# Loading the weights of two stages within the stages in front of them

**Profile.** The page is one execution under the profiler, slowest core; times in us unless marked ns, Lnnn a source line. Parts: engine busy times, 40 slices in busy tenths (PEclk is TensorE's granted clock), DMA queues, the critical chain, the costliest instruction groups (busy, mean ns, idle before and its releaser), DMA issues. The chain is left out here.

```text
span 2970.8 us, 36719 instructions
## 1 busy us (share of the span) xinstructions
PE 2498.8 (84%) x12104; PEld 1115.6 (38%) x12104; DVE 2245.7 (76%) x3054; ACT 1831.1 (62%) x3278; POOL 790.4 (27%) x525
## 2 busy tenths in 40 slices
PE   7666966668999889999967899999899999897885
PEld 2222322225777437776321223322432343233332
DVE  6999699977887448886348998799789979960335
ACT  5334543337888459886442876787688668864453
POOL 3668256765444025442030010001000000000121
PEclk7779977888999989999986999999999999998998
DMA  2223032320000000000010010001000100001000
GB/s 82 99 85 113 9 115 71 106 80 1 2 1 2 31 7 2 1 2 1 0 33 36 26 39 17 28 14 39 18 33 9 39 17 34 8 2 50 0 14 14
DMA packets 28835, 95.18 MB, mean 32 GB/s; under 512 B 5588, under 2 KB 6720, under 8 KB 26048
## 3 DMA queue, kind: packets, MB, share of 16 engines
q1 hardware_dynamic: 28080, 90.81, 8.9%
q10 hardware_dynamic: 576, 2.10, 0.2%
HBM read 81.49 MB, written 11.40 MB: 31 GB/s over the span
## 5 line engine op out<-in xcount | busy, mean ns | idle before, releaser
L1666 ACT ACTIVATE d_PT<-d_ps 128x512 f32<-128x512 f32 x1024 | 569.7, 595 | 188.2 <-PE d_ps L1604 182.6
L1879 DVE TENSOR_REDUCE d_mx<-d_ps 128x1 f32<-128x1024 f32 x512 | 609.0, 1218 | 55.6 <-PE d_ps L1554 51.2
L1604 PE MATMUL d_ps<-d_QS,d_KS 128*128 128x512 bf16 x1024 | 371.5, 387 | 58.7 <-ACT d_PT L1666 42.7
L222 PE MATMUL m_ps<-m_hC,m_ident 128*128 128x512 f32 x512 | 302.0, 724 | 108.8 <-POOL m_hC L216 99.9
L414 ACT ACTIVATE m_ps<-m_dt,m_neg_a 128x512 f32<-128x512 f32 x256 | 176.5, 691 | 324.0 <-DVE m_hs L568 211.4
L1554 PE MATMUL d_ps<-d_KS,d_QS 96*128 96x512 bf16 x1024 | 327.6, 403 | 44.2 <-DVE d_mx L1879 17.8
L1615 PE MATMUL d_ps<-d_PT,d_Vd 128*9 128x512 f32 x2048 | 271.4, 602 | 0.7 <-ACT d_PT L1666 0.7
L216 POOL TENSOR_TENSOR m_hC<-m_hs,m_Cs 128x1024 f32<-128x1024 f32 x86 | 211.1, 2459 | 192.8 <-DVE m_hs L568 183.9
L1604 PEld LDWEIGHTS d_ps<-d_QS,d_KS 128*128 128x128 bf16 x1024 | 93.8, 97 | 390.8 <-ACT d_PT L1666 330.1
L824 POOL TENSOR_TENSOR l_t<-l_t 128x512 f32<-128x512 f32 x128 | 162.8, 1272 | 214.6 <-DVE l_t L1167 214.6
L222 PEld LDWEIGHTS m_ps<-m_hC,m_ident 128*128 128x128 f32 x512 | 106.3, 223 | 275.9 <-POOL m_hC L216 175.7
(11 more groups left out here) (318 smaller groups left out, 4825.6 us busy)
## 6 DMA issues: line engine op xcount, KB each, us to landing
m_Cs<-m_scratch_c SPq DMA_DIRECT2D x64, 512.0 KB, 3.8
m_xpad<-m_scratch_b SPq DMA_DIRECT2D x32, 512.0 KB, 4.8
d_KS<-d_scratch_qk SPq DMA_DIRECT2D x16, 576.0 KB
d_QS<-d_scratch_qk SPq DMA_DIRECT2D x48, 192.0 KB
d_scratch_qk<-d_shared SPq DMA_DIRECT2D x24, 256.0 KB, 3.4
xT<-in_xT SPq DMA_DIRECT2D x4, 512.0 KB, 3.7
l_tab<-in_l_tables SPq DMA_DIRECT2D x2, 1024.0 KB, 4.9
summed<-d_shared ACTq DMA_DIRECT2D x4, 512.0 KB, 2.6
```

Source lines behind the costliest of these rows:

```text
L222: mm = pe.matmul(out[:, c * HALF:(c + 1) * HALF], lhsT, rhs(c), start=start, stop=stop)
L1604: pe.matmul(ps[:, e % 2], KS[:, h, kb * P:(kb + 1) * P], QS[:, h, c * HALF:(c + 1) * HALF], start=True, stop=True).then_inc(st_mm, 1)
L1666: act.activation(PT[:, n % 2, e // 2, e % 2 * HALF:(e % 2 + 1) * HALF], ps[:, e % 2], ACT.Exp).then_inc(exp_a, 1)
L1879: dve.tensor_reduce(mx[:, k:k + 1], slot(*job), AX_X, ALU.max).then_inc(empties(*job), 1)
```

**Old kernel.**

| what | us |
|---|---|
| median of three runs | 2975.46 (2974.59 to 2978.57) |
| profiled execution: time / span | 2972.58 / 2970.8 |
| granted PE clock, share of full | 0.932 |
| busy PE / DVE / ACT / POOL | 2498.8 / 2245.7 / 1831.1 / 790.4 |
| last operation of the local stage (DVE) ends | 1521.67 |
| first operation of the dense stage (POOL) starts | 1521.96 |
| PE's first projection in the dense stage starts | 1532.07 |
| ACT's first sparse tile starts | 1548.80 |
| issue of the final stage's four loads of the sums, in all | 12.56 |

**Task.**

```python
# L1_attn: heads of 8 features, 16 heads; one sequence b at a time
scores = jnp.einsum('bhqd,bhkd->bhqk', q, k) / math.sqrt(dh)
attn = jax.nn.softmax(scores, axis=-1)
dense_output = (attn @ v, heads side by side) @ out_proj_w.T + out_proj_b
aw = jax.nn.softmax(jnp.einsum('bqr,bkr->bqk', Q, K) / math.sqrt(R), axis=-1)
topv, topi = jax.lax.top_k(aw, kk)          # the largest 20% of a row
sparse_output = (aw kept at topi, divided by its row sum) @ V
sig = jax.nn.sigmoid(lam)
x = _layernorm(src + sig * dense_output + (1.0 - sig) * sparse_output, ln1_g, ln1_b)
ff = jax.nn.relu(x @ ff1_w.T + ff1_b) @ ff2_w.T + ff2_b
x = _layernorm(src + _layernorm(x + ff, ln2_g, ln2_b))
# L1_ffn: h = relu(x W_fc)^2, y = h W_proj, 5 spiking steps on y; residual and norm
```

**Modification.** The five weights of the dense stage and the parameters of the final stage are loaded by SP at the end of its program in the local stage. Four weights of the final stage are loaded in the dense stage into the space of Qs and Ks, once the last of the dense stage's row selections has begun. The sums of the first three sequences are read back from DRAM in the dense stage, into rows of d; the last is written there directly and is not stored. The memsets of QS and of two PSUM banks, and the scaling of wo and bo, come behind the DVE's first two projections. KS is filled with ones by one memset in place of zeros and then ones in three rows. PE's waits at the head of the stage move to the steps that use what is waited for.

```diff
 # local stage, end of SP's program (ahead: five dense weights, f_par)
+                for dst, src in ahead:
+                    sp.dma_start(dst, src).then_inc(ahead_ld, 16)
+                sp.wait_ge(ahead_ld, 16 * len(ahead))
 # dense stage: buffers
-        Qs, Ks = sb("Qs", [P, T]), sb("Ks", [P, T])
+        Qs, Ks = (late[:, 2 * i:2 * i + 2].rearrange("p a t -> p (a t)") for i in range(2))
-        d = sb("d", [P, NBLK, T])
+        d = wide
 # SP
-                for dst, src in ((wqk, w_qk), (wv, w_v), (wo, w_o), (par_s, par), (vb, vbias)):
-                    sp.dma_start(dst[:], src).then_inc(loaded, 16)
-                sp.wait_ge(made_v, 1)
-                sp.wait_ge(rows_p, 2)
...
+                        if b == 0 and g == 0:          # in load_heads
+                            sp.wait_ge(made_v, 3)
+                            sp.wait_ge(rows_p, 1)
...
-                sp.wait_ge(sum_out, 16 * B)
+                sp.wait_ge(sel_v, NBLK * (B - 1) + 1)
+                for dst, src in later:
+                    sp.dma_start(dst, src).then_inc(later_ld, 16)
+                sp.wait_ge(sum_out, 16 * (B - 1))
+                await_filled(sp, "turn_weights", B - 1, NBLK - 1)
+                for b in range(B - 1):
+                    sp.dma_start(wide[:, b], summed[:, b * T:(b + 1) * T]).then_inc(s_loaded, 16)
+                sp.wait_ge(later_ld, 16 * len(later))
+                sp.wait_ge(s_loaded, 16 * (B - 1))
 # POOL
-                pool.memset(KS[64:P].rearrange("p h t -> p (h t)").bitcast(F32), 0.0).then_inc(rows_p, 1)
+                pool.memset(KS[64:P].rearrange("p h t -> p (h t)").bitcast(F32), TWO_ONES).then_inc(rows_p, 1)
                 pool.wait_ge(rows_p, 1)
-                pool.memset(KS[MAXROW:MAXROW + 3].rearrange("p h t -> p (h t)").bitcast(F32), TWO_ONES).then_inc(rows_p, 1)
-                pool.wait_ge(rows_p, 2)
 # PE
-                pe.wait_ge(loaded, 16 * NLD)
-                pe.wait_ge(made, 4 + RANKS)
-                pe.wait_ge(made_v, 3)
 # DVE: from the head to behind the second projection
-                dve.memset(QS[64:P].rearrange("p h t -> p (h t)").bitcast(F32), 0.0).then_inc(made_v, 1)
-                dve.memset(banks(6), 0.0).then_inc(made_v, 1)
-                dve.wait_ge(loaded, 16 * NLD)
...
+                        if b == 0 and i == 1:
+                            dve.memset(QS[64:P].rearrange("p h t -> p (h t)").bitcast(F32), 0.0).then_inc(made_v, 1)
+                            dve.memset(banks(6), 0.0).then_inc(made_v, 1)
+                            dve.wait_ge(sig_v, 2)
+                            dve.tensor_scalar(wo[:], wo[:], sig[:, 2:3], None, ALU.mult).then_inc(sig_v, 1)
+                            dve.tensor_scalar(bo[:], par_s[:, BO:BO + 1], sig[:, 2:3], None, ALU.mult).then_inc(sig_v, 1)
...
-                        dve.scalar_tensor_tensor(f, slot(*job), bo[:], xT[:, b * T:(b + 1) * T], ALU.add, ALU.add).then_inc(empties(*job), 1)
+                        dve.scalar_tensor_tensor(f if b + 1 < B else wide[:, B - 1], slot(*job), bo[:], xT[:, b * T:(b + 1) * T], ALU.add, ALU.add).then_inc(empties(*job), 1)
 # final stage: its loads and the waits on them go
-        s_in = sb("s_in", [P, B * T])
+        s_in = wide[:, 0:B].rearrange("p b t -> p (b t)")
-                for dst, src in ((par_s, par), (w1, w_1), (w2, w_2), (wf, w_fc), (wp, w_proj)):
-                    sp.dma_start(dst[:], src).then_inc(loaded, 16)
-                for b in range(B):
-                    if b >= 1:
-                        sp.wait_ge(s_loaded, 16 * b)
-                    sp.dma_start(s_in[:, b * T:(b + 1) * T], summed[:, b * T:(b + 1) * T]).then_inc(s_loaded, 16)
-                pe.wait_ge(loaded, 16 * NLD)
```

More of the change, by code:

```diff
@@ L685, in local_order, with local_attention_stage @@
     return [step[1:] for step in sorted(steps, key=lambda step: step[0])]
-def local_attention_stage(nc, xT, w_qk, w_v, w_o, w_1, w_2, par, tables, qk_scale):
+def local_attention_stage(nc, xT, w_qk, w_v, w_o, w_1, w_2, par, tables, qk_scale, ahead, ahead_ld):
     with ExitStack() as ctx:
@@ L1356, in stage_order, with dense_attention_stage @@
     return [step[1:] for step in sorted(steps, key=lambda step: step[0])]
-def dense_attention_stage(nc, xT, w_qk, w_v, w_o, par, vbias, summed):
+def dense_attention_stage(nc, xT, small, late, wide, summed, later, later_ld):
     with ExitStack() as ctx:
@@ L1366, in sem @@
             return ctx.enter_context(nc.semaphore("d_" + name))
[L1368 to L1372, removed]
+        wqk, wv, wo, par_s, vb = small
         sig = sb("sig", [P, 4])
@@ L1414, in banks @@
             return ps[:, n:n + 2].rearrange("p b t -> p (b t)")
-        loaded, made, made_v, rows_p = sem("loaded"), sem("made"), sem("made_v"), sem("rows_p")
+        made, made_v, rows_p = sem("made"), sem("made_v"), sem("rows_p")
+        s_loaded = sem("s_loaded")
         sig_a, sig_v = sem("sig_a"), sem("sig_v")
@@ L1428, in dense_attention_stage @@
         sum_v, sum_out = sem("sum_v"), sem("sum_out")
-        NLD = 5
         NST, NPO = 4, 6
@@ L1590, in task @@
                         g, = at
+                        pe.wait_ge(made, 4 + RANKS)
                         pe.wait_ge(max_v, NMAX * b + (g + 1) * GH * NBLK)
@@ L1613, in task @@
                             await_emptied(pe, "dense_v", n // NSTEP)
+                        if n == 0:
+                            pe.wait_ge(made, 4 + RANKS)
+                            pe.wait_ge(made_v, 3)
                         for h4 in range(GH):
@@ L1653, in _ @@
             def _(act):
-                act.wait_ge(loaded, 16 * NLD)
                 act.preload_act_table_set(LOG_AND_EXP)
                 act.activation(sig[:, 0:1], par_s[:, LAM:LAM + 1], ACT.Exp, scale=-1.0).then_inc(sig_a, 1)
-                act.wait_ge(made_v, 3)
+                act.wait_ge(made_v, 1)
                 def task(name, b, *at):
@@ L1748, in task @@
                         act.activation(ctxT[:], slot(*job), ACT.Copy).then_inc(empties(*job), 1)
-                    elif name == "store_out":
+                    elif name == "store_out" and b + 1 < B:
                         await_emptied(act, "out", b)
@@ L1768, in _ @@
                 dve.tensor_scalar(sig[:, 3:4], sig[:, 2:3], -1.0, 1.0, ALU.mult, ALU.add).then_inc(sig_v, 1)
[L1769 to L1773, removed]
                 def split_max(b, g):
@@ L1892, in task @@
                         dve.tensor_scalar(qf[:, i], slot(*job), par_s[:, col:col + 1], scale, ALU.add, ALU.mult).then_inc(empties(*job), 1)
+                        if b == 0 and i == 1:
[4 more added lines that the diff above has]
+                            dve.tensor_scalar(bo[:], par_s[:, BO:BO + 1], sig[:, 2:3], None, ALU.mult).then_inc(sig_v, 1)
+                            dve.wait_ge(sig_v, 5)
+                            dve.wait_ge(made, 4 + RANKS)
                     elif name == "dense_v":
@@ L2007, with feed_forward_stage @@
          "var4 ln4 exp4 norm4").split()
-def feed_forward_stage(nc, xT, summed, w_1, w_2, par, w_fc, w_proj, out):
+def feed_forward_stage(nc, xT, wide, late, par_s, out):
     with ExitStack() as ctx:
@@ L2016, in sem @@
             return ctx.enter_context(nc.semaphore("f_" + name))
-        w1, w2 = sb("w1", [P, DFF]), sb("w2", [P, NCH, D])
-        wf, wp = sb("wf", [P, DFF]), sb("wp", [P, NCH, D])
-        par_s = sb("par", [P, NPAR4])
+        w1, wf = late[:, 0], late[:, 2]
+        w2, wp = (late[:, 2 * i + 1].rearrange("p (j e) -> p j e", j=NCH) for i in range(2))
         bias1, bias2 = sb("bias1", [P, NCH]), sb("bias2", [P, 1])
@@ L2036, in feed_forward_stage @@
         ps = ctx.enter_context(nc.psum_tensor("f_ps", [P, 8, HALF], F32))
-        loaded, made, s_loaded, stored = sem("loaded"), sem("made"), sem("s_loaded"), sem("stored")
+        made, stored = sem("made"), sem("stored")
         enc_pe, enc_act, enc_dve = sem("enc_pe"), sem("enc_act"), sem("enc_dve")
         spk_pe, spk_act, spk_dve, spk_pool = sem("spk_pe"), sem("spk_act"), sem("spk_dve"), sem("spk_pool")
-        NLD = 5
         def at(steps, b, step, u):
@@ L2118, in enc @@
                     if step == "centre1":
-                        pe.wait_ge(s_loaded, b * 16 + 16)
                         pe.wait_ge(enc_dve, before(ENC_DVE, b))
@@ L2264, in build, with sb @@
 def build(nc, d, out):
-    with nc.sbuf_tensor("xT", [P, B * T], F32) as xT:
+    with ExitStack() as ctx:
+        def sb(name, shape):
+            return ctx.enter_context(nc.sbuf_tensor(name, shape, F32))
+        xT = sb("xT", [P, B * T])
         mamba_stage(nc, xT, *(d[n] for n in ("xT", "m_w_in", "m_par", "m_w_bc", "m_w_dtlo", "m_w_dt", "m_w_out")))
-        local_attention_stage(nc, xT, *(d["l_" + n] for n in ("w_qk", "w_v", "w_o", "w_1", "w_2", "par", "tables", "qk_scale")))
+        small = [sb("d_wqk", [P, 4, P]), sb("d_wv", [P, 2, P]), sb("d_wo", [P, D]), sb("d_par", [P, NPAR3]), sb("d_vb", [P, 2, P])]
```

(11 more changed lines are left out.)

**Forecast.** Two serial stretches, the dense stage's head and its change to the final stage, were taken to move all that follows: 2975.46 - 9 - 7.9 = 2958.6 us, range 2953.0 to 2965.5.

**Outcome.** New time over old: 0.9944, so faster.

The changed kernel took 2958.93 us (median of six runs, 2956.51 to 2962.73); the kernel before took 2977.13 us in the six runs beside it (2974.59 to 2981.05). The ratio is 0.9944 with a 95% interval of 0.9931 to 0.9956, or about 18 us less. The two profiled executions differ by less: spans of 2970.8 and 2959.2 us, 11.6 us apart.

The account below looks back on a forecast made before the run.

Parts of the forecast that it names:

- 9 us at the head of the dense stage: Head of dense stage: TensorE, DVE and ACT work under POOL's one memset; 9.7 us earlier splits, counted as 9 us gained.
- 7.9 us at the change to the final stage: Dense to final stage: with weights and sums in SBUF, TensorE starts at 2725.4 in place of 2733.33, 7.9 us earlier.
- TensorE waits for POOL's constants alone: Start of final stage: last sum at 2724.31, plus 0.3 to the stage and 0.83 for POOL's constants, gives 2725.4.
- the early reads of the sums would land late: Foot of dense stage: feared late reads which, with the DVE memset locked behind POOL, leave some 5 us gain, 2970 us.
- The 12.56 us: Foot of dense stage: time taken for reading four sums, set against some 28 us available to the early reads from 2696.
- the splits start when POOL's one memset ends, 9.7 us earlier: Head of dense stage: POOL's first split starts at 1523.37 + 6.92 = 1530.3 in place of 1540.00.
- The 0.7 us taken off: Head of dense stage: 9.7 us counted as 9, since moved DVE work may stand behind POOL's splits, delaying first row maxima.

**Why the prediction was right, and which terms of it were off.**

The prediction was 2958.6 us, by two gains on serial stretches: 9 us at the head of the dense stage, where TensorE, DVE and ACT were to work on the projections under the one memset of KS that is left on POOL, and 7.9 us at the change to the final stage, where the store of the last sum and the loads of weights and sums were to fall away. 2958.93 us was measured. The main cause is that pair of gains: in the traces POOL's first split of q and k came 9.63 us earlier, of which 7.2 us reached the exponents, and the first layer-norm matmul of the final stage 8.83 us earlier. Each was isolated. With the foot alone undone (final weights and sums loaded at the head of the final stage again) the kernel took 2967.2 us; with the head alone undone (dense weights, two memsets and the DVE's memsets in front of the projections) 2965.6 us; the kernel before beside them took 2976.3 us. So the foot is worth 2967.2 - 2958.9 = 8.3 us or 2976.3 - 2965.6 = 10.7 us, the head 6.7 us or 9.1 us, by which pair one takes. The changed kernel was timed in another set of runs, and single executions of one kernel lie up to 16 us apart (2959.29 to 2975.09 with the foot undone); times alone do not size them closer. The traces do.

**The foot: predicted 7.9 us, 8.83 us in the trace.** The step "TensorE waits for POOL's constants alone" held: POOL's constants released TensorE, whose first matmuls came 7.86 us earlier behind the DVE's last operation (9.02 to 1.16 us). The term left out was the clock. TensorE was idle for 2.48 us in place of 10.34 us, and the eight small bias matmuls took 1.05 us (granted clock 1.00) in place of 1.87 us (0.50), so the first layer-norm matmul came 8.83 us earlier. Neither set of loads was the whole wait: with the sums alone stored and read late again, 4.4 us of the 8.83 remained, and with the weights late as well 0.5 us. That the early reads of the sums would land late, as the prediction feared, did not happen: they were issued 30 us ahead of the last sum and had landed within 5.8 us. The 12.56 us that it calls the reading of four sums is the stretch of their issues; the last landed later still.

**The head: predicted 9 us, 7.2 to 7.7 us in the trace.** The step "the splits start when POOL's one memset ends, 9.7 us earlier" held: they came 9.63 us earlier, counted from the end of the local stage. The 0.7 us taken off because the DVE's moved work might stand behind POOL's splits and hold back the first row maxima was wrong in size and in cause. The DVE's moved memset of QS took 6.88 us beside POOL's splits, as it had beside POOL's memset, and neither was drawn out; the scaling of wo was done at 1537.43, before the first maximum of the sparse attention could start (1538.23). What held the first maxima back was TensorE: it ran the first sparse tile (the first 128 rows of the sparse scores) at the half level of its clock (granted 0.50, 1.00 before), 3.89 us to the first maximum in place of 2.00. So 9.63 - 1.89 = 7.74 us arrived at the maxima and 7.73 us at ACT's first sparse tile. At the first exponent, 91 us later, it was 7.17 us; the last 0.6 us was not traced to a row.

**Neither half of the change at the head is worth much alone.** With the second memset of KS put back on POOL the first split came 2.65 us earlier than in the kernel before; with the DVE's memsets in front of the projections again it came 1.44 us earlier. Both together gave 9.63 us. The split needs POOL free and the projections evicted (moved from PSUM to SBUF by the DVE, then rounded by ACT), and in the kernel before these two were done within 3 us of each other (POOL stood idle for 2.73 us in front of the split). Since the half clock in the first sparse tile costs 1.6 to 1.9 us in either kernel, 0.76 us and -0.22 us were left at ACT's first sparse tile. These kernels took 2966.9 and 2967.7 us, no better than the one with the head undone whole (2965.6 us).

**The sum.** By the traces it is 7.2 + 8.8 = 16.0 us, under the forecast of 16.9 us; the medians of the time say 18.2 us, with an interval of 13.1 to 20.5 us (0.9956 and 0.9931 of 2977.13 us). That the time fell within 0.4 us of the forecast is in part luck. The two misses offset each other in part; the forecast also started from 2975.46 us for the kernel before, which took 2977.13 us in the six runs beside the result, so a gain 1.3 us above the forecast met a start 1.7 us above it; and the time can't be read so closely.

**Why the two profiles show 11.6 us only.** The profiled execution of the kernel before took 2972.58 us, 4.6 us under its median, and that of the changed kernel 2960.97 us, 2.0 us over its own. Through most of the dense stage the changed kernel is ahead by a steady 8.5 us, of which 1.4 us lie in front of the stage. It loses 2.1 us in the last sequence and 1.7 us in its last projection, mostly in the two stretches that the view below gives (granted clock 0.57 in each; the kernel before has 1.00 throughout 2650 to 2724). The timeline of POOL shows the first loss, before and after:

```profile
2469.15 1.90 POOL L1536 TENSOR_TENSOR d_so<-d_so,d_rz 128x1024 f32<-128x1024 f32 x1 [164.52 <-DVE d_so L1969]
2704.79 1.89 POOL L1536 TENSOR_TENSOR d_so<-d_so,d_rz 128x1024 f32<-128x1024 f32 x1 [233.74 <-DVE d_so L1969]
```

```profile
2460.61 1.90 POOL L1539 TENSOR_TENSOR d_so<-d_so,d_rz 128x1024 f32<-128x1024 f32 x1 [164.52 <-DVE d_so L1972]
2698.40 1.89 POOL L1539 TENSOR_TENSOR d_so<-d_so,d_rz 128x1024 f32<-128x1024 f32 x1 [235.89 <-DVE d_so L1972]
```

```profile
2648.00:2652.00 4.00, 4.00 (x22) 0.83 (x15) 0.00 (x0) 1.60 (x4) 0.00 (x0) 0.57 0.38 113
2713.00:2717.00 4.00, 4.00 (x12) 2.69 (x13) 0.00 (x0) 0.00 (x0) 0.00 (x0) 0.57 0.00 0
```

Some 0.5 us of the first loss came ahead of the fall of the clock: from the store of the last maxima to their load back 3.00 us passed in place of 2.52, before the loads of the final weights were issued, and TensorE waited 1.93 us for them (1.50 before). In the one other profile with a fall there, that of the kernel with the second memset of KS put back, it waited 2.00 us, and in the five without one 0.29 to 1.50 us.

The early loads of the final weights do not bring the falls about by themselves: the kernel in which only the sums are stored and read late again issues the same loads at 2645 to 2647 us and keeps the full level (1.00) from 2600 us to the end of its dense stage, as the view of stretches shows:

```profile
2600.00:2715.00 115.00, 100.80 (x635) 44.26 (x627) 46.74 (x78) 70.96 (x121) 1.90 (x1) 1.00 0.03 10
```

That kernel has no early reads of the sums. The clock fell in the last projection (granted 0.51 to 0.57) in three of the four profiles of kernels that read the sums early, and in none of the three that read them late (1.00). The reads had landed some 17 us ahead of it; they are not excluded as a cause, and no run tests it. What makes the clock fall in one profile and not in another was not found.

From the first layer-norm matmul on, the final stage took 235.19 us before and 237.14 us after; in the profiles of the five kernels with a part of the change undone it took 232.6 to 237.6 us. With that the two profiles add up: 8.54 - 2.15 - 1.66 + 8.83 - 1.95 = 11.61 us. Of all seven kernels, the four that start it within 3.2 us of the DVE lie at 236.8 to 237.6 us and the three that start it later at 232.6 to 236.4 us. Whether an earlier start costs the stage a microsecond or two of clock stays open: it is one profile of each.

**What to carry to other kernels.**

At the change from one stage to the next, write down the chain from the last operation of one to the first of the other (here store, barrier, weights, sums), and move every link of it that another stage can carry: with the sums alone stored and read late again, half of the gain stayed away. Where a step waits for two engines that end at nearly the same time, price the change on either alone at the small difference between them, not at the length of what is taken away. And where the start of a stage moves, look at TensorE's granted clock in its first matmuls, which may take back or add a microsecond or two.

**What the runs showed of the hardware.**

One DVE operation from SBUF to SBUF, the scaling of wo, waited for POOL's instruction to end; a DVE memset did not, nor did four operations from SBUF to SBUF on 128x1 (0.14 to 0.16 us each beside the same memset of KS, in the kernel before). The scaling of wo (128x128, fp32) took 0.28 us with POOL idle, 5.06 us beside POOL's memset of KS, ending with it, and 1.06 us when it was issued in the middle of one of POOL's splits. The memset of QS on the DVE took 6.88 us beside POOL's memset (6.92 us) and 6.88 us beside POOL's splits (4.20 us for two, 4.21 us without it). In the kernel before, the wait of that scaling kept the DVE from evicting the first projection until 1537.41, 5.34 us behind the start of TensorE's projections; with POOL idle it was 3.90 us, and those 1.44 us are all that the dropped memset gave at the first split while the DVE's memsets stood first.

The Trainium skill's page "SBUF — State Buffer", section "Who interferes with whom", says that tensor_scalar on the DVE can enter a mode that takes the port pair it shares with GpSimd, that whoever comes first holds the pair for its whole instruction while the other fully blocks, and that a DVE instruction with at most one SBUF input outside those modes does not contend. By that rule the scaling of wo waits, if it runs in that mode, and the memset does not; the traces agree, with 5.06 against 0.28 us for the one and 6.88 us in both cases for the other.

The granted clock in the first sparse tile was 0.50 after TensorE had been idle for 4.94 us (changed kernel) and 11.91 us (second memset of KS put back); it was as low (0.54 over the tile) in the kernel with the DVE's memsets first, where the idle time was 2.30 us, and it was 1.00 in the kernel before after 2.92 us. The idle time just ahead of a matmul does not alone tell its clock.
